# Three counting passes, the scaling by gates and six output adds moved in the instruction orders of a graph-attention expert kernel

## The edit

`EARLY` grows from chunks 0 and 1 to chunks 0 to 3: ScalarE scales all four experts of these, tile by tile, between the Gelus, and GpSimd (which scaled two of the four in chunks 2 and 3) now scales in chunks 4 to 7 only. The three counts move in TensorE's stream: the first from after chunk 0 to inside chunk 1, the second from after chunk 1 to inside chunk 3, the third from inside chunk 3 to after chunk 4. ScalarE's `relayout`, `weights`, `finish_exp` and `finish_gate` get new places among the Gelus. On VectorE the stores of chunks 0 to 5 move ahead of the last gates; chunks 0 and 1 stood right behind them and 2 to 5 behind the last mix.

```diff
--- before.py
+++ after.py
@@ -83,7 +83,7 @@
 PARTS_OF = [(0, 2 * GT), (2 * GT, 3 * GT), (3 * GT, T)]
 
 
-EARLY = range(2)
+EARLY = range(4)
 LATE = range(3 * GT // (CH // P), J)
 
 
@@ -788,9 +788,6 @@
                     experts(0, 0, 1)
                 elif i == STEPS + VAR2 + 1:
                     experts(0, 1)
-                    pe.wait_ge(s_small, SMALLS)
-                    mm(hist_ps, zero_b[:, :], zero_b[:, :], start=True, stop=False).then_inc(s_hist, 1)
-                    count_hot(0)
                 j = (i - SPREAD2) // MT - 1
                 if j >= 0 and (i - SPREAD2) % MT == 0:
                     pe.wait_ge(s_rec2, j + 1)
@@ -798,17 +795,22 @@
                     spread(rstd2, j, B_LN2, ident, s_bc2)
 
             pe.wait_ge(s_tn, J - 1)
-            experts(1)
+            experts(1, 0, 3)
+            pe.wait_ge(s_small, SMALLS)
+            mm(hist_ps, zero_b[:, :], zero_b[:, :], start=True, stop=False).then_inc(s_hist, 1)
+            count_hot(0)
+            experts(1, 3)
+            experts(2)
+            experts(3, 0, 2)
             count_hot(1)
-            experts(2)
-            experts(3, 0, 3)
+            experts(3, 2)
+            experts(4)
             count_hot(2)
-            experts(3, 3)
             mm(hist_ps, zero_b[:, :], zero_b[:, :], start=False, stop=True).then_inc(s_hist, 1)
             pe.wait_ge(s_tnl, 1)
             pe.wait_ge(s_full, 1)
             mm(flag_ps, flag1[:, 0:1], mean_m[:, 0:1], start=True, stop=True).then_inc(s_fullm, 1)
-            with pe.Fori(4, J) as j:
+            with pe.Fori(5, J) as j:
                 experts(j)
 
 
@@ -1019,20 +1021,23 @@
             hidden(1, 0, 1)
             outputs(0)
             hidden(1, 1, EXPERTS)
+            hidden(2, 0, 1)
+            outputs(1)
+            hidden(2, 1, 2)
             relayout(0)
-            outputs(1)
-            weights(0)
-            hidden(2, 0, EXPERTS)
+            hidden(2, 2, EXPERTS)
             hidden(3, 0, 1)
             outputs(2)
-            hidden(3, 1, 3)
-            relayout(1)
-            weights(1)
-            hidden(3, 3, EXPERTS)
+            weights(0)
+            hidden(3, 1, EXPERTS)
             hidden(4, 0, 1)
-
             outputs(3)
             hidden(4, 1, 3)
+            relayout(1)
+            hidden(4, 3, EXPERTS)
+            outputs(4)
+            weights(1)
+            hidden(5, 0, 3)
             act.wait_ge(s_flag, 1)
             full = act.value_load(flag[0:1, 0:1], min_val=0, max_val=1)
             with act.If(full):
@@ -1040,43 +1045,44 @@
                     act.wait_ge(s_dl, i + 1)
                     A(d_z, d_z, ACT.Exp).then_inc(s_de, 1)
             finish_exp(0)
-            hidden(4, 3, EXPERTS)
-            hidden(5, 0, 1)
-            outputs(4)
-            finish_gate(0)
-            hidden(5, 1, 2)
-            scale_early(0, 0)
-            hidden(5, 2, 3)
-            scale_early(0, 1)
             hidden(5, 3, EXPERTS)
-            scale_early(0, 2)
             hidden(6, 0, 1)
-            relayout(2)
             outputs(5)
             hidden(6, 1, 2)
+            finish_gate(0)
+            relayout(2)
+            hidden(6, 2, 3)
+            scale_early(0, 0)
+            hidden(6, 3, EXPERTS)
+            scale_early(0, 1)
             weights(2)
-            scale_early(0, 3)
-            hidden(6, 2, 3)
-            scale_early(1, 0)
-            hidden(6, 3, EXPERTS)
-            finish_exp(1)
             hidden(7, 0, 1)
             outputs(6)
+            scale_early(0, 2)
+            hidden(7, 1, 2)
+            scale_early(0, 3)
+            finish_exp(1)
+            hidden(7, 2, 3)
+            scale_early(1, 0)
+            hidden(7, 3, EXPERTS)
             scale_early(1, 1)
-            hidden(7, 1, 2)
             relayout_last(1)
+            outputs(7)
             finish_gate(1)
+            scale_early(1, 2)
             weights_last(1)
-            hidden(7, 2, 3)
-            scale_early(1, 2)
-            hidden(7, 3, EXPERTS)
             scale_early(1, 3)
-            outputs(7)
-            scale(2)
-            scale(3)
+            scale_early(2, 0)
+            scale_early(2, 1)
+            scale_early(2, 2)
+            scale_early(2, 3)
+            scale_early(3, 0)
             relayout_last(0)
+            scale_early(3, 1)
+            scale_early(3, 2)
             weights_last(0)
             finish_exp(2)
+            scale_early(3, 3)
             scale(4)
             scale(5)
             finish_gate(2)
@@ -1787,23 +1793,27 @@
             logits_last(1)
             gates(1)
             sums_last(1)
+            store(0)
+            store(1)
             dve.wait_ge(s_d, done[0])
             logits_last(0)
             with dve.If(full):
                 dense_maxima(2)
             shares(2)
+            store(2)
             sums_last(0)
             dve.wait_ge(s_d, done[0])
             with dve.If(full):
                 dense_sums(2)
+            store(3)
             scores(2)
+            store(4)
+            store(5)
             ranks(2)
             gates(2)
-            for j in range(2):
-                store(j)
             for j in LATE:
                 mix(j)
-            for j in range(2, J):
+            for j in LATE:
                 store(j)
```

## The program it belongs to

```python
x = x + conv(ln_c(x), W, b)
t = to_tokens(x)
h = (ln(t) @ W_gat).reshape(M, HEADS, NUM_EXPERTS)
e = leaky_relu(a_src[src] + a_dst[dst])          # one logit per edge and head
alpha = exp(e - max by dst) / sum by dst
agg = segment_sum(h[src] * alpha, dst) + b_gat
scores = layernorm(agg).reshape(M, HEADS, NUM_EXPERTS).mean(1)
topk_s, topk_i = top_k(scores, 2);  w = softmax(topk_s)
for ei in range(NUM_EXPERTS):
    g = where(topk_i == ei, w, 0).sum(-1)
    out = out + g * (gelu(x @ W1[ei] + b1[ei]) @ W2[ei] + b2[ei])
x = from_tokens(t + out)
```

## Where the time went without the edit

| what | value |
|---|---|
| time, median of 3 runs (lowest to highest) | 397.92 us (397.68 to 398.27) |
| the profiled execution: its time, its span | 396.34 us, 394.6 us |
| PE busy | 344.5 us, 87% of the span |
| DVE busy | 317.3 us, 80% |
| ACT busy | 227.3 us, 58% |
| POOL busy | 208.3 us, 53% |
| the chain that ended last | DVE 65%, PE 20%, issue 7%, ACT 4%, DMA 3% |
| scaling of one 128x128 tile on ScalarE, mean | 396 ns (x32, chunks 0 and 1), 393 ns (x40) |
| the same on GpSimd, mean | 381 ns (x40) |

### Profiler output for the unedited kernel

One profiled execution on the slowest core, in us unless ns is written; L12 is line 12 of the kernel. 1 busy time (PEld: TensorE's weight loads), 2 busy tenths in 40 slices (PEclk: granted clock), 3 DMA queues, 4 the chain that ended last, 5 costly groups with the idle time before them and its releaser, 6 DMA issues.

```text
span 394.6 us, 6690 instructions
## 1 busy us (share of the span) xinstructions
PE 344.5 (87%) x2034; PEld 231.9 (59%) x2034; DVE 317.3 (80%) x1377; ACT 227.3 (58%) x448; POOL 208.3 (53%) x243
## 2 busy tenths in 40 slices
PE   4989899999999999889089859999997988879926
PEld 2744455656556554448086656859574745549926
DVE  0599999999996999979938989997849068852985
ACT  4567677777777767452004614254567698678520
POOL 3213172727243512017778777777777777795020
PEclk9899999999999999999779969999999999969976
DMA  6940000000083000041111001100121011100014
GB/s 218 409 139 2 0 2 0 2 2 0 5 127 42 2 0 2 1 34 9 8 10 7 11 7 9 8 9 9 9 12 8 8 7 9 9 4 0 2 54 159
DMA packets 14522, 13.36 MB, mean 34 GB/s; under 512 B 8716, under 2 KB 12564, under 8 KB 14103
## 3 DMA queue, kind: packets, MB, share of 16 engines
q1 hardware_dynamic: 10390, 11.64, 10.8%
q0 software_dynamic: 4096, 1.32, 5.7%
HBM read 10.42 MB, written 2.52 MB: 33 GB/s over the span
## 4 chain that ended last, share of the span: by engine, by line
DVE 65%; PE 20%; issue 7%; ACT 4%; DMA 3%; POOL 0%; POOLq 0%; DVEq 0%; SPq 0%; ACTq 0%
DVE work L1329 8%; DVE work L1335 8%; DVE work L1172 6%; DVE work L1168 6%; DVE work L1110 6%; DVE work L1106 5%; PE bank L725 4%; PE bank L703 4%; PE bank L715 4%; PE bank L828 3%; DVE half_k L1106 2%; DVE work L1228 2%; DVE prod L1488 2%; DVE numb L1491 2%; DVE work L1361 1%
## 5 line engine op out<-in xcount | busy, mean ns | idle before, releaser
L596 POOL DMA_INDIRECT G<-feat_d,slot_s x128 | 133.6, 1044 | 46.5 <-issue 38.7
L950 ACT ACTIVATE hid<-bank,b_sb 128x512 f32<-128x512 f32 x64 | 42.7, 691 | 68.3 <-PE bank L703 68.2
L703 PE MATMUL bank<-xc,w_sb 128*128 128x512 f32 (+1 forms) x128 | 62.9, 618 | 9.6 <-ACT hid L950 9.6
L759 PE MATMUL bank<-work 128*128 128x512 f32 x128 | 66.4, 601 | 3.2 <-POOL work L537 1.6
L715 PEld LDWEIGHTS bank<-w_sb,hid 128*128 128x128 f32 x512 | 61.1, 194 | 10.6 <-issue 9.6
L715 PE MATMUL bank<-w_sb,hid 128*128 128x128 f32 x512 | 62.7, 278 | 0.0
L914 ACT ACTIVATE work<-bank 128x512 f32<-128x512 f32 x64 | 38.3, 601 | 19.1 <-PE bank L751 18.2
L725 PE MATMUL bank<-work 128*128 128x128 bf16 x396 | 27.6, 238 | 17.5 <-DVE work L1335 17.4
L703 PEld LDWEIGHTS bank<-xc,w_sb 128*128 128x128 f32 x128 | 21.9, 194 | 32.5 <-ACT hid L950 20.6
L1329 DVE TENSOR_SCALAR work<-both_b 128x264 bf16<-128x264 bf16 x192 | 33.2, 348 | 8.7 <-PE bank L725 7.8
L919 ACT ACTIVATE work<-work 128x512 f32<-128x512 f32 x64 | 40.1, 628 | 0.0
(11 more groups left out here) (227 smaller groups left out, 587.4 us busy)
## 6 DMA issues: line engine op xcount, KB each, us to landing
work<-in_L_ffn_edge_index SPq DMA_DIRECT2D x2, 2048.0 KB, 14.3
x_sb<-in_x SPq DMA_DIRECT2D x4, 512.0 KB, 15.1
G<-feat_d,slot_s POOLq DMA_INDIRECT x128, 2.8
out<-x_sb SPq DMA_DIRECT2D x8, 256.0 KB, 2.2
work<-cold_d SPq DMA_DIRECT2D x8, 192.0 KB, 4.7
w_sb<-in_L_ffn_W SPq DMA_DIRECT2D x1, 512.0 KB
w_sb<-in_L_ffn_W SPq DMA_DIRECT2D x2, 256.0 KB
feat_d<-F SPq DMA_DIRECT2D x1, 280.0 KB, 7.0
```

What stands on the lines that cost most here:

```text
L596: pool.indirect_dma_start(out=G[:, g * S + i, :], out_offset=None, in_=feat_d[:, :], in_offset=bass.IndirectOffsetOnAxis(ap=slot_s[:, g, i ...
L703: mm(bank[f][:, :], w1_sb[:, e, f * P:(f + 1) * P], xc[:, bass.ds(j * CH, CH)], start=True, stop=True).then_inc(s_hid, 1)
L759: mm(bank[B_OUT + k2 % 2][:, :], tT[:, b * MT + m2, :], sim2[:, (i - LAG) % 4, :], start=(m2 == 0), stop=(m2 == MT - 1)).then_inc(s_out, 1)
L950: A(hid[:, e % 2, f, :], bank[f][:, :], ACT.Gelu, bias=b1_sb[:, e, f:f + 1]).then_inc(s_gelu, 1)
```

## On the chip

The edit saved 1.4% of the run time.

The changed kernel took 391.69 us (median of four runs, 389.52 to 393.25) against 397.80 us for the kernel before (396.42 to 398.27). The ratio is 0.986, 95% interval 0.982 to 0.990: 1.4% faster. Timed again beside another set of runs, 392.69 against 396.98 us, the ratio was 0.9894 (0.9857 to 0.9931).

The account below looks back on a forecast made before the run. TensorE's waits for VectorE's planes and the serial end behind the last gates were taken to bound the kernel. Layout -5.5, stores +2.7 and waiting +1 gave about -2 us; forecast 395.5 us, 8 in 10 between 390.5 and 400.5.

Parts of the forecast that it names:

- What bounds the kernel: Whole kernel: TensorE waits 11.3 and 6.1 us for VectorE's one-hot planes before two counts; the end hangs on the last gates.
- The waits on TensorE go: TensorE, middle: counts moved behind more experts take both waits for VectorE's planes away, 17.4 us, not all of it surviving.
- ScalarE and TensorE stall for gathers instead: Middle: running ahead, both engines stall where a group's layout must await its gathers, and again at the third group.
- The experts end 12 us sooner: TensorE: after new stalls and about 6 us more scaling on ScalarE, the experts end some 12 us sooner.
- The failed step: ScalarE's last layout: most early scaling stands ahead, so it starts about 5.5 us sooner, not at the gathers' 352 us.
- The stores cost 2.7 us and perhaps 1 us of waiting: VectorE's critical stretch: stores of chunks 2 to 5 add 4 x 0.68 = 2.7 us, plus perhaps 1 us awaiting TensorE's transposes.
- The rival, stores held up 5 us by slow transposes: Transposes at 6.5 us a chunk let chunk 5's store delay the last gates 5 us or more: about 400.5 us; slower: 0.21.
- The sum: Whole kernel: -5.5 + 2.7 + 1 is about -2 us; likeliest gain put at 2.4 us, 395.5 us.

## Review

### Why the prediction was right in direction and short in size

The main cause, with its number: the last gathers were laid out by ScalarE at 351.3 instead of 361.4 us, so the last logits on VectorE, and all that hangs on them, began 10.2 us sooner. About a third of that, 3.3 us, was given back by four stores put into the critical stretch of VectorE, from these logits to the last gates. With that layout moved back to 361.4 us in the changed kernel, everything else kept, the time was 1.0016 of the kernel before (0.999 to 1.0042); with the layout and the last exponentials alone moved ahead in the kernel before, no count touched, it was 0.9841 (0.9797 to 0.9886), as fast as the whole change (0.986). In the change itself the layout came sooner by the counts' new places and ScalarE's new order together: with these kept, and scaling and stores put back as before, the kernel took 387.8 us, ratio 0.9793. How much each of the two did, no run separates.

Point by point:

- *What bounds the kernel.* The prediction named two things. One was that the end hangs on the last gates, and these on the moment at which ScalarE lays out the last gathers. That held: the kernel with only the layout moved back and the one with only it moved ahead show it. The other was TensorE's waits in the middle, 17.4 us. They did not bound the end by themselves: with the experts 15.5 us sooner and the layout late, the time was that of the kernel before, 2.1 us of early stores included.
- *The waits on TensorE go.* They did: 11.28 and 6.10 us became 0.36 us and none. Missed was that the counts would also run shorter. Before, each count began after an idle stretch (11.28 and 6.10 us) and had a granted clock of 0.80 and 0.72 (9.50 and 10.41 us); after, without the idling, it was 1.00 (7.74 and 7.73 us). That is 4.4 us more. The Trainium skill, "TensorE: Matmul & The Clock Gate", section "What's actually happening", has the engine at 1.2 GHz when idle and at 2.4 GHz when busy; the rows agree.
- *ScalarE and TensorE stall for gathers instead.* They did, 4.9, 4.9 and 4.7 us on ScalarE before three layouts, and 2.3, 3.0 and 5.1 us on TensorE.
- *The experts end 12 us sooner.* It was 17.5 us. At the first two counts 17.0 us of waits and 4.4 us of slow clock went; by the difference, 3.9 us were lost again, most of it in stalls for ScalarE.
- *The failed step: "most of the early scaling then stands ahead of the last layout, so it starts about 5.5 us sooner, not at the 352 us that the gathers allow".* The mechanism was right and the term was mis-sized: the logits began 10.2 us sooner, at 352.0 us, within half a microsecond of what the gathers allow. With the experts ending 5.5 us sooner than assumed, the early scaling (24 tiles in 7.1 us, 344.2 to 351.4 us) was done when the last gathers landed. The last gather was issued at 348.4 us and landed about 2.4 us later, 350.8. That this is the limit shows in the kernel with less scaling ahead of the layout, where ScalarE stood idle 3.9 us until the gathers had landed.
- *The stores cost 2.7 us and perhaps 1 us of waiting.* The stretch from the last logits to the last scaling grew from 18.6 to 21.9 us, by 3.3 us. With these stores back behind the last mix the kernel took 387.0 us, ratio 0.9782, 3 to 4.5 us faster than with them. This term held.
- *The rival, stores held up 5 us by slow transposes.* It didn't come. VectorE waited 0.74 us for TensorE at the store of chunk 3 and not at all at those of chunks 4 and 5; 96 matmuls of chunks 3 to 5 ran in 10.98 us, 3.7 us a chunk, and the 64 ahead of them, behind 3.3 us of idling, in 9.04 us.
- *The sum.* -5.5 + 2.7 + 1 should have been -10.2 + 3.3 = -6.9, and the spans differ by 6.8. The time moved from 397.8 to 391.7 us, by 6.1 us (4.3 us when it was timed again), where 395.5 was forecast with a range of 390.5 to 400.5.

What was not asked: the prediction weighed what the change would do to the layout's time and took the counts for the means to it, but that time could be had without them, by moving that layout and the exponentials behind it on ScalarE.

What the change couples is worth knowing too. With the counts alone put back, the kernel took 433.8 us, ratio 1.096: ScalarE's new order lets the first layout wait for chunk 2, chunk 2 then waits behind the second count, and VectorE's planes for the third count wait behind the first layout's sums, so TensorE stood still for 24.3 us. The changed order and the changed counts are one change.

### What to carry to other kernels

Find the one instruction from which the end is a fixed serial distance (here a layout of 0.6 us on an engine that is busy 58% of the span), and ask what stands ahead of it in its own queue that nobody needs yet; moving that behind it cost nothing here, and it gave as much as the whole change, with experts that end 17.5 us sooner. The Trainium skill, "Perfetto Trace Analysis", section "Identifying the Most-Contended Engine", says to optimize the engine of highest occupancy first, but to judge TensorE by MFU and the share of its weight loads and not by its matmul row. In the profile before, TensorE's matmul row was the busiest (87%), its weight loads took 59%, and VectorE was busy 80%. This case agrees that the matmul row is no guide: with the experts on TensorE 15.5 us sooner and the layout late, nothing was won (ratio 1.0016); the gain lay in a gap of 11.6 us in front of VectorE's last logits, which a layout on ScalarE (58%) ended. Work put into the critical stretch to fill waits, like the four stores, has to fit into the waits: 4 x 0.68 us of stores lengthened the stretch by 3.3 us.

### What the runs showed of the hardware

The clock of the last transposes depends on whether TensorE idles before them. The same 32 matmuls of the last two chunks took 6.54 us before and 6.59 us after, behind 7.3 and 9.7 us of idling, and 4.15 us in the kernel whose only move was the earlier layout, where TensorE idled 0.7 us. With the four stores put back it was 5.47 us behind 4.9 us of idling, and with the layout late 6.51 us behind 19.2 us. The stretches, by kernel (us from:to, length, busy time and instructions of each engine, granted clock, share of DMA, GB/s); before, after, layout moved ahead:

```profile
384.90:391.40 6.50, 6.49 (x32) 6.35 (x32) 5.04 (x13) 0.00 (x0) 0.00 (x0) 0.56 0.47 174
```

```profile
378.00:384.60 6.60, 6.57 (x32) 6.40 (x32) 2.76 (x9) 0.00 (x0) 0.00 (x0) 0.56 0.10 40
```

```profile
378.60:382.80 4.20, 4.10 (x32) 3.72 (x32) 4.20 (x12) 0.00 (x0) 0.00 (x0) 1.00 0.16 59
```

A granted clock of 0.56 is little above the lower level of 1.2 GHz, 1.00 is 2.4 GHz. In the last kernel chunks 2 to 5 are scaled late, so their transposes fill the time in which VectorE makes the last gates, and the 32 matmuls are 2.4 us shorter; from the last scaling to the end it was 12.6 us there and 13.8 us before, so 1.2 us of that reached the end. Finishing the transposes early, as the change does, lets the clock fall just ahead of the matmuls that matter.

One VectorE instruction took very different times while GpSimd scaled tiles back to back. It adds two tiles of 128x320 and starts the last logits. In the kernel with the four stores put back it took 2.80 us (timeline, 350 to 356 us):

```profile
349.93 5.16 POOL L630 TENSOR_SCALAR work<-work,gate 128x128 f32<-128x128 f32 x13
...
351.49 2.80 DVE L1460 TENSOR_TENSOR zl<-by_feat,AD 128x320 f32<-128x320 f32 x1 [0.23 <-ACT by_feat L960]
```

It took 4.97 us in the one traced execution of the kernel with scaling and stores as before. With GpSimd in its scalings just the same it took 0.54 us before, 0.49 us with the layout moved ahead and 0.61 us in both traced executions of the whole change; with GpSimd at rest, in the kernel with the late layout, 0.49 us. It stands in the critical stretch, so the kernel with the stores put back could be some 2 us faster in this execution. The Trainium skill, "SBUF — State Buffer", section "Who interferes with whom", says that a VectorE instruction with two SBUF inputs contends with a GpSimd instruction that reads SBUF. The two long rows fit that, but the same overlap mostly cost 0.1 us or nothing, and no run here took the scalings away, so the cause of the 2.2 us is argued and not shown, and why it is irregular stays open.
